# P's high half times V's high and low rows as one matmul of 512 columns, with a PSUM bank per tile of a pair

## The diff under test

In `p_times_v` each tile of a pair gets a PSUM bank of its own, `ps_u[:, t]`. P's high half meets V's high and low rows, which lie side by side, in one matmul of 512 columns: the high product lands in the bank's first half, the low one in its second; P's low half by V's high rows still adds to the first half. The last pair keeps the two matmuls of 256 columns. The rows are now read from PSUM in two instructions for each tile (`value_rows`), at step 2 instead of step 3, the first of which adds the bias that `side_rows` added; `side_rows` adds to that, and `es_rows` writes the result. TensorE's first chunk of a tile waits until `value_rows` has read that tile's bank for the pair before. Not shown: in period 10 and 11 the first pair's calls follow the same order; a small matmul at period 6 writes its two columns to the end of a `ps_q` bank; the last pair's tile t = 1 accumulates in `ps_u[:, 1]` in place of `ps_w`.

```diff
@@ -1085,26 +1086,25 @@
                         pe.wait_ge(*turned(u))
                         if u < LAST:
                             pe.wait_ge(*turned_low(u))
-                        if u == LAST + 1:
-                            pe.wait_ge(s_o11, NPER)
                         if n == 0:
                             pe.wait_ge(s_vlo, (g + 1) * CPG // 2)
                         if g == 0 and t == 0:
                             if n == 0:
                                 pe.wait_ge(s_gev, 5)
                                 pe.wait_ge(s_sidec, 2)
-                            if n >= 2:
-                                pe.wait_ge(s_c1, 2 * (n - 1))
-                    acc = ps_u[:, n % 2, t * D:(t + 1) * D]
-                    if u >= LAST and t:
-                        acc = ps_w[:, 0:D]
-                    opens = kc == 0 and (t == 0 or u >= LAST)
+                        if g == 0 and n >= 1:
+                            pe.wait_ge(s_c1, 2 * (n - 1) + t + 1)
+                    acc = ps_u[:, t, 0:D]
                     end = kc == T - 1
                     turn = p_turned(u)
-                    nc.tensor.matmul(acc, turn[:, 0, j], v_rows[:, kc, 0:D], start=opens, stop=False,
-                                     skip_group_check=True)
-                    nc.tensor.matmul(acc, turn[:, 0, j], v_rows[:, kc, D:2 * D], start=False, stop=False,
-                                     skip_group_check=True)
+                    if n == NP - 1:
+                        nc.tensor.matmul(acc, turn[:, 0, j], v_rows[:, kc, 0:D], start=kc == 0, stop=False,
+                                         skip_group_check=True)
+                        nc.tensor.matmul(acc, turn[:, 0, j], v_rows[:, kc, D:2 * D], start=False, stop=False,
+                                         skip_group_check=True)
+                    else:
+                        nc.tensor.matmul(ps_u[:, t], turn[:, 0, j], v_rows[:, kc], start=kc == 0, stop=False,
+                                         skip_group_check=True)
                     done = nc.tensor.matmul(acc, turn[:, 1, j], v_rows[:, kc, 0:D], start=False, stop=end,
                                             skip_group_check=True)
                     if j == CPG - 1:
...
@@ -1557,48 +1559,51 @@
                     dve.wait_ge(s_w, n + 1)
                     nc.vector.tensor_tensor(wes[:, :], w3[:, :, 1], mu[:, n % 4, :, 1], ALU.mult).then_inc(s_wes, 1)
 
+            def value_rows(n, t):
+
+                dve.wait_ge(s_pv, 2 * NG * n + 2 * NG - 1 + t)
+                dve.wait_ge(s_ru, n + 1)
+                if n >= 1:
+                    dve.wait_ge(s_c2, 2 * (n - 1) + t + 1)
+                nc.vector.scalar_tensor_tensor(r12[:, t], ps_u[:, t, 0:D], r_u[:, t:t + 1], blv_b[:, :], ALU.mult, ALU.add
+                                               ).then_inc(s_c0, 1)
+                dve.wait_ge(s_c0, 2 * n + t + 1)
+                nc.vector.scalar_tensor_tensor(r12[:, t], ps_u[:, t, D:2 * D], r_u[:, t:t + 1], r12[:, t], ALU.mult, ALU.add
+                                               ).then_inc(s_c1, 1)
+
             def side_rows(n, t):
 
-                if n >= 1:
-                    dve.wait_ge(s_c1, 2 * n)
+                dve.wait_ge(s_c1, 2 * n + t + 1)
                 dve.wait_ge(s_w, n + 1)
                 if n == 0:
                     dve.wait_ge(s_gev, 7)
-                nc.vector.scalar_tensor_tensor(r12[:, t], gv_b[:, :], w3[:, t, 0:1], blv_b[:, :], ALU.mult, ALU.add
+                nc.vector.scalar_tensor_tensor(r12[:, t], gv_b[:, :], w3[:, t, 0:1], r12[:, t], ALU.mult, ALU.add
                                                ).then_inc(s_r, 1)
                 dve.wait_ge(s_r, 4 * n + 2 * t + 1)
                 nc.vector.scalar_tensor_tensor(r12[:, t], bev_b[:, :], w3[:, t, 1:2], r12[:, t], ALU.mult, ALU.add
                                                ).then_inc(s_r, 1)
 
-            def local_rows(n):
-                dve.wait_ge(s_pv, 2 * NG * (n + 1))
-                dve.wait_ge(s_ru, n + 1)
+            def keys_t3_low(g):
+                dve.wait_ge(s_t3hi, g + 1)
+                nc.vector.tensor_tensor(plain(g, 0, 1, 1), ps_q[:, g % 2].rearrange("p (j q) -> p j q", q=P),
+                                        plain(g, 0, 1, 0), ALU.subtract).then_inc(s_t3, 1)
+
+            def es_rows(n):
+                dve.wait_ge(s_e, n + 1)
+                if n >= QH:
+                    dve.wait_ge(s_wes, n - QH + 1)
                 if n == NP - 2:
                     dve.wait_ge(s_plo, LAST)
                 elif n >= 1:
                     dve.wait_ge(s_out, 16 * n)
                 for t in range(2):
-                    dve.wait_ge(s_c2, 2 * n + t + 1)
-                    nc.vector.scalar_tensor_tensor(t_rows(n)[:, t], ps_u[:, n % 2, t * D:(t + 1) * D], r_u[:, t:t + 1],
-                                                   r12[:, t], ALU.mult, ALU.add).then_inc(s_c1, 1)
-
-            def keys_t3_low(g):
-                dve.wait_ge(s_t3hi, g + 1)
-                nc.vector.tensor_tensor(plain(g, 0, 1, 1), ps_q[:, g % 2].rearrange("p (j q) -> p j q", q=P),
-                                        plain(g, 0, 1, 0), ALU.subtract).then_inc(s_t3, 1)
-
-            def es_rows(n):
-                dve.wait_ge(s_e, n + 1)
-                if n >= QH:
-                    dve.wait_ge(s_wes, n - QH + 1)
-                for t in range(2):
                     dve.wait_ge(s_r, 4 * n + 2 * t + 2)
                     scale = wes[:, t:t + 1] if n >= QH else w3[:, t, 1:2]
-                    nc.vector.scalar_tensor_tensor(r12[:, t], ps_q[:, t, 0:D], scale, r12[:, t], ALU.mult,
+                    nc.vector.scalar_tensor_tensor(t_rows(n)[:, t], ps_q[:, t, 0:D], scale, r12[:, t], ALU.mult,
                                                    ALU.add).then_inc(s_c2, 1)
 
             def row_top(n):
-                dve.wait_ge(s_c1, 2 * n + 2)
+                dve.wait_ge(s_c2, 2 * n + 2)
                 if n == NP - 2:
                     dve.wait_ge(s_next, 32)
                 else:
...
@@ -1790,14 +1798,14 @@
                         out12(old)
                     if p < NPER:
                         add11(p)
+                    if step == 2 and ended:
+                        value_rows(done, 0)
                     if wino(old):
                         out22(old)
                     if p < NPER:
                         add22(p)
                     if project:
                         q_rows(m)
-                    if step == 2 and ended:
-                        side_rows(done, 0)
                     if step == 3 and (p + 5) // NG < NP and p >= 16:
                         mx_scale((p + 5) // NG)
                     if step == 0 and p >= 12 and p != NPER:
...
@@ -1807,8 +1815,12 @@
                     if p == PC:
                         keys_t3_low(2)
                         keys_t3_low(3)
+                    if step == 2 and ended:
+                        side_rows(done, 0)
                     if wino(old):
                         out21(old)
+                    if step == 2 and ended:
+                        value_rows(done, 1)
                     if p == NPER:
                         row_max(n)
                         row_top(NP - 3)
...
@@ -1826,8 +1838,6 @@
                         row_max(n)
                     if step == 1 and ended:
                         weights(done)
-                    if step == 3 and ended:
-                        local_rows(done)
 
 
             n = NP - 1
```

More of the change, by code:

```diff
@@ L74, in build @@
         ps_pro = ps_u[:, 1]
+        ps_tops = ps_q[:, 1, 2 * D - 2:2 * D]
         ps_norm = ps_x[:, 0, D:D + 1]
@@ L227, in build @@
         s_exp, s_ge, s_phi, s_plo, s_pv = (sem(n) for n in ("s_exp", "s_ge", "s_phi", "s_plo", "s_pv"))
-        s_den, s_w, s_e, s_c1, s_c2, s_r, s_fin = (
-            sem(n) for n in ("s_den", "s_w", "s_e", "s_c1", "s_c2", "s_r", "s_fin"))
+        s_den, s_w, s_e, s_c0, s_c1, s_c2, s_r, s_fin = (
+            sem(n) for n in ("s_den", "s_w", "s_e", "s_c0", "s_c1", "s_c2", "s_r", "s_fin"))
         s_nrm, s_nsum, s_ncl, s_nscale, s_unw, s_mwhi, s_mwlo, s_wvhi, s_wvlo = (
@@ L1116, in keys_t3_sum @@
                     pe.wait_ge(s_qf, PC - 3)
+                    pe.wait_ge(s_ncl, 1)
                 else:
@@ L1301, in _ @@
                     pe.wait_ge(s_nrm, 2)
+                    pe.wait_ge(s_qf, 7)
                     pe.wait_ge(s_vlo, T // 2)
-                    nc.tensor.matmul(ps_u[:, 1, 0:2], ones32[:, :], nrm[:, :], start=True, stop=True).then_inc(s_nsum, 1)
+                    nc.tensor.matmul(ps_tops, ones32[:, :], nrm[:, :], start=True, stop=True).then_inc(s_nsum, 1)
                 n = p // NG + 1
@@ L1421, in weight_scales @@
                 dve.wait_ge(s_nsum, 1)
-                nc.vector.tensor_scalar(ncl[:, :], ps_u[:, 1, 0:2], TINY, 2.0 ** -13, ALU.max, ALU.mult).then_inc(s_ncl, 1)
```

(16 more changed lines are left out.)

## The program it belongs to

```python
h = jnp.maximum(_layernorm(x), 0.0)                      # keys and values come from h
lQ = masked_x @ Wlq;  lK = h @ Wlk;  lV = h @ Wlv + blv
gQ = masked_x @ Wgq;  gK = h_bar @ Wgk;  gV = h_bar @ Wgv + bgv   # h_bar: mean over the rows of h
es = masked_x @ Wes;  eV = masked_x @ Wev + bev
local_scores = jnp.where(adj, lQ @ lK.T * scale, -1e9)
global_scores = gQ @ gK.T * scale
max_score = max(local_scores over a row, global_scores, es)
le, ge, ee = exp(each - max_score)
denom = sum(le) + ge + ee
res = le / denom @ lV + ge / denom * gV + ee / denom * eV
out = x + jnp.maximum(res, masked_x)
```

## Where the time went without the edit

| | |
|---|---|
| time, median of 3 runs | 737.04 us (735.83 to 738.10) |
| span of the profiled execution | 734.2 us |
| TensorE matmul, busy | 722.9 us (98%), 5248 matmuls |
| TensorE weight load, busy | 511.6 us (70%) |
| VectorE busy | 570.9 us (78%), 1352 instructions |
| ScalarE busy | 531.8 us (72%) |
| GpSimd busy | 431.8 us (59%) |
| granted TensorE clock | 1.000 of full speed over the span |
| chain that ended last | TensorE 87%, GpSimd 4%, DMA 3%, issue 2%, VectorE 2%, ScalarE 2% |
| TensorE, 250 to 650 us | busy 100.00 of every 100 us |

### One profiled run, no edit

The page is one execution under the profiler, slowest core; times in us unless marked ns, Lnnn a source line. Parts: engine busy times, 40 slices in busy tenths (PEclk is TensorE's granted clock), DMA queues, the critical chain, the costliest instruction groups (busy, mean ns, idle before and its releaser), DMA issues.

```text
span 734.2 us, 15026 instructions
## 1 busy us (share of the span) xinstructions
PE 722.9 (98%) x5248; PEld 511.6 (70%) x5248; DVE 570.9 (78%) x1352; ACT 531.8 (72%) x705; POOL 431.8 (59%) x298
## 2 busy tenths in 40 slices
PE   8899999999999999999999999999999999999998
PEld 7567566676766776776767777676776777676777
DVE  6887888868787797878887887887878887876644
ACT  5865876776777677777877687678767777677690
POOL 3769689645555564556445555555546555654493
PEclk9999999999999999999999999999999999999999
DMA  7694577869789897987877798889878798887697
GB/s 246 137 180 105 118 164 157 162 144 196 154 179 167 166 178 140 203 154 176 173 170 159 152 202 143 189 158 175 176 167 163 152 208 150 178 166 179 117 173 166
DMA packets 364716, 121.93 MB, mean 166 GB/s; under 512 B 324832, under 2 KB 364640, under 8 KB 364640
## 3 DMA queue, kind: packets, MB, share of 16 engines
q1 hardware_dynamic: 364096, 120.44, 81.4%
q10 hardware_dynamic: 544, 0.52, 0.2%
HBM read 36.57 MB, written 4.19 MB: 56 GB/s over the span
## 4 chain that ended last, share of the span: by engine, by line
PE 87%; POOL 4%; DMA 3%; issue 2%; DVE 2%; ACT 2%; SPq 1%; DVEq 0%; ACTq 0%; POOLq 0%
PE ps_u L1104 14%; PE ps_u L1106 14%; PE ps_u L1108 14%; PE ps_x L1002 7%; PE ps_x L1003 7%; PE ps_x L1001 7%; PE ps_q L928 4%; PE ps_v L1001 4%; PE ps_v L1003 4%; PE ps_v L1002 3%; PE ps_w L1001 2%; PE ps_w L1002 2%; PE ps_w L1003 2%; DMA s<-x 1%; DMA hT<-v_rows 1%
## 5 line engine op out<-in xcount | busy, mean ns | idle before, releaser
L610 POOL TENSOR_TENSOR p_base<-s,p_base 128x1024 f16<-128x1024 f32 x112 | 242.3, 2163 | 227.7 <-ACT p_base L813 222.9
L1104 PE MATMUL ps_u<-v_rows,pT_base 128*128 128x256 f16 x968 | 263.8, 273 | 0.6 <-DMA pT_base<-bias 0.6
L1106 PE MATMUL ps_u<-v_rows,pT_base 128*128 128x256 f16 x968 | 263.9, 273 | 0.0
L1108 PE MATMUL ps_u<-v_rows,pT_base 128*128 128x256 f16 x968 | 263.8, 273 | 0.0
L776 ACT ACTIVATE bias<-adj,big 128x1024 f32<-128x1024 uint8 x127 | 156.4, 1237 | 139.9 <-DVE bmax L1471 131.6
L789 ACT ACTIVATE s<-s,negm,invc 128x1024 f32<-128x1024 f32 x128 | 157.0, 1227 | 6.9 <-DVE negm L1527 6.9
L813 ACT ACTIVATE p_base<-s 128x1024 f16<-128x1024 f32 x122 | 129.0, 1057 | 6.2 <-DMA hW<-p_base 1.1
L1104 PEld LDWEIGHTS ps_u<-v_rows,pT_base 128*128 128x128 f16 x968 | 94.7, 98 | 53.1 <-issue 0.8
L1106 PEld LDWEIGHTS ps_u<-v_rows,pT_base 128*128 128x128 f16 x968 | 94.7, 98 | 52.2
L1471 DVE CUSTOM_DVE_ANT_0 s<-ps_x,bias 128x512 f32<-128x512 f32 x128 | 87.2, 686 | 47.2 <-PE ps_x L1003 43.6
L1108 PEld LDWEIGHTS ps_u<-v_rows,pT_base 128*128 128x128 f16 x968 | 94.7, 98 | 11.0
(11 more groups left out here) (241 smaller groups left out, 1271.8 us busy)
## 6 DMA issues: line engine op xcount, KB each, us to landing
adj<-adj SPq DMA_DIRECT2D x64, 256.0 KB, 3.1
pT_base<-p_base SPq DMA_TRANSPOSE x238, 3.2
s<-x SPq DMA_DIRECT2D x7, 512.0 KB, 4.8
f32q<-mx SPq DMA_DIRECT2D x14, 256.0 KB, 3.7
xm<-x SPq DMA_DIRECT2D x14, 256.0 KB, 3.0
xm<-mx SPq DMA_DIRECT2D x14, 256.0 KB, 3.5
out<-t_sb SPq DMA_DIRECT2D x14, 256.0 KB, 2.5
mxT_f<-mxT SPq DMA_DIRECT2D x4, 256.0 KB, 3.0
```

Of the source, the lines that this page charges most:

```text
L610: nc.gpsimd.tensor_tensor(p_rows(u)[:, 1], s32[:, p % NS, u % 2], p_rows(u)[:, 0], ALU.subtract).then_inc(s_plo, 1)
L1104: nc.tensor.matmul(acc, turn[:, 0, j], v_rows[:, kc, 0:D], start=opens, stop=False, skip_group_check=True)
L1106: nc.tensor.matmul(acc, turn[:, 0, j], v_rows[:, kc, D:2 * D], start=False, stop=False, skip_group_check=True)
L1108: done = nc.tensor.matmul(acc, turn[:, 1, j], v_rows[:, kc, 0:D], start=False, stop=end, skip_group_check=True)
```

## Forecast, written ahead of the run

TensorE, busy 98% of the span, was taken to bound the kernel. From 737.0 us, 2.5 us of saved matmul gaps came off and 1.3 us of waits were added: near 735.8 us, range 733.0 to 739.5.

## Timing with the edit

Change in run time: +1.1%.

The changed kernel takes 746.06 us (median of 4 runs, 744.44 to 748.65) against 737.47 us before: ratio 1.0108, 95% interval 1.0082 to 1.0134. It is 8.6 us slower. Its profiled execution took 744.44 us, with a span of 742.5 us against 734.2 us.

The account below looks back on a forecast made before the run.

Parts of the forecast that it names:

- the matmul saves 2.5 us: TensorE, 15 of 16 pairs of tiles: each merged matmul saves a gap of about 0.0026 us, 960 times, 2.5 us.
- two deadlines: Step 2: tile 0's bank read before the next pair's first chunk; ps_v evicted before its matmul, 0.3 us of slack.
- 0 to 0.2 us lost per pair: Before the matmul at 433.62: ps_v's eviction ends near 433.8 in such a pair, on time in others; 1.3 us in all.
- the 1.9 us of reads: VectorE, period where rows now leave PSUM: all four reads fall there, 1.9 us more, though only 0.95 us more per pair.
- The strongest way to the other side: Matmul after ps_v's eviction: new reads not absorbed, TensorE loses 0.5 us at each of 14 pairs, giving 741.5 us.

Follow-up runs that it names:

- both edits together: Changed kernel with the first pair's weights and first reads earlier, and only the bank's first half read for pairs 2 to 16: 739.02 us, ratio 1.0017.

## Review

### Why the prediction was wrong

The forecast was 735.8 us, in a range of 733.0 to 739.5; it is 746.1. It came from 737.0 us less 2.5 us of matmuls plus 1.3 us of waits. The term that failed is the waits: in place of 1.3 us the profiled execution shows about 10, 2.9 at the first pair and 7.1 at the later ones.

**What holds: the matmul saves 2.5 us.** It was said that merging two matmuls of 256 columns saves no column but one gap of 0.0026 us, 960 times. A period of seven score products and 16 chunks goes from 9.77 to 9.73 us, 16 x 0.0026. (The rounded 0.109 and 0.216 us that the forecast set beside it give 0.002; the finer means below give 0.0026.) The Trainium skill, "TensorE: Matmul & The Clock Gate", section "Wait — 56ns, not 53.3ns?", states such a fixed cost for each matmul at full clock, about 2.5 ns; the traces agree: 0.1092 and 0.2158 us between starts are 256 and 512 columns at 2.4 GHz and 2.5 ns each. The end of the kernel saw none of it: with the wide matmul taken apart again and nothing else undone the kernel took 745.1 us, with it 746.1. The wide matmul is not the loss either.

**What failed first: the first pair was taken for like the others, and was not priced.** The forecast set two deadlines in a typical pair. The dearest single wait stands before the second pair's first chunk, in a stretch with another order of its own: TensorE is 2.8 us idle, as VectorE first forms the first pair's weights, one instruction of which lasts 1.93 us beside GpSimd, evicts two banks, and only then reads the bank that this chunk writes. The kernel before has the same order on VectorE without harm, since its second pair has another bank. With those weights and reads moved earlier the kernel took 742.0 us, 4.1 us less. Only 1.7 us of that are waits in its trace (0.8 us at the first pair, where a wait of 1.2 us opens one period on, and 0.9 later), and about 1.8 us is the granted clock, by the executions' means. The clock may belong to the wait: in three of the four traces with a wait of 2.8 us or more there, the granted clock fell to 1.2 GHz around its end, 1.7 us more. But in the changed kernel's own trace it did not; there it fell in period 4, long before.

**What failed second: 0 to 0.2 us lost per pair, 1.3 us in all.** The forecast held that VectorE's new reads are nearly absorbed before the eviction of ps_v. The place was right, the full stretch where rows now leave PSUM, but not the size. From period 13 to 63 TensorE falls 5.0 us behind although its matmuls are 2.1 us shorter, so it waits 7.1 us. In most pairs the loss is the 0.2 us of the forecast's upper end (0.11 and 0.10 us at two places), every pair and not every other; and in four places 0.8 to 1.6 us are lost at once. The forecast let the side rows wait out less of GpSimd when started later, which was to pay for most of the 1.9 us of reads, and took one pair for all. In six pairs, that one among them, it is so: their four instructions take 4.1 us instead of 5.6. In the others it is not: in the pair at 350 to 358 us they take 5.4 us instead of 5.6, two of them 2.40 and 2.07 us, with the reads added on top, and in each of the last two pairs 2 us more than before. Over the 15 pairs it is 66.2 us instead of 70.3, 0.3 us less per pair. At 350 to 358 us VectorE has no idle time, and TensorE waits 1.6 us. With one of the two reads per tile left out TensorE fell only 0.8 us behind from period 13 to 63, so 4.2 of the 7.1 us are the second read's. Of the 2.9 us that stay, 2.2 are lost in periods 27 and 30; with the wide matmul taken apart and both reads kept it is 0.4 us there, so they seem to hang on when VectorE's work falls. In one of these places two VectorE instructions for two and four numbers last 1.83 and 2.00 us beside GpSimd's in a kernel that has the wait, and 0.17 and 0.16 us ahead of GpSimd's in one that has not; no run shows this cause by itself.

**The main cause** is therefore VectorE's order: reads of PSUM put ahead of work that TensorE needs, in a stretch that has no idle time for them. With the first pair's weights and reads earlier and, for the later pairs, one of the two reads per tile left out, and TensorE's program left alone, the kernel took 739.0 us instead of 746.1: 7.0 of the 8.6 us lost (6.7 by the ratios). In the profiled executions 5.9 us of this are TensorE's waits; about 1.1 us is clock, by the means over all executions (2.4 us lost in the changed kernel, 1.3 here, estimates from the granted clocks). The strongest way to the other side that the forecast named, the reads not absorbed at 0.5 us for each of 14 pairs, is the same mechanism, and its 7 us is near the 7.1 measured. That is in part luck, as the loss is not 0.5 us for each pair: most lose 0.2 us and a few lose 0.8 to 1.6. It was put at 741.5 us, outside the range; the first pair comes on top.

**Open:** whether the clock's part has to do with the change. By the mean granted clocks the changed kernel's four executions lost 2.4 us to it and 26 of the kernel before 0.9 on average, so that about 1.5 of the 8.6 us may be clock. The fall in period 4 stands in two of the four traces with the long wait for the first pair's reads (that of the changed kernel and that with one read left out) and in one of the four without (both edits together), behind the same small matmuls; executions of the kernel before show such a mean clock of 0.995 to 0.998 too, 10 of 26.

### What to carry to other kernels

Before a double buffer is given up to make one matmul out of two, list for each bank who reads it last and where that reader stands in its engine's order, for the first and the last round too, since an order that harmed nobody can now hold up TensorE. What is gained from merging two matmuls with the same weights is one fixed gap, here 0.0026 us each; here four reads of half a microsecond on another engine, where it had no idle time, outweighed 960 such gaps. And where an engine's instructions last from 0.5 to 2.4 us by what runs beside them, one pair is no measure for all: read the slack in the pairs where it is least. Busy shares don't tell: VectorE is 78% busy before and after.

### What the runs showed of the hardware

**Short VectorE instructions that end with GpSimd's.** In the changed kernel's trace the 30 side rows of one line take from 0.47 to 2.20 us, those of the other from 0.48 to 2.40. The 31 of them that last over 0.49 us all end 0.27 to 0.29 us after a GpSimd instruction does. The 60 reads of the same 256 columns from PSUM all lie between 0.468 and 0.485 us, though 44 of them overlap a GpSimd instruction. Instructions for two numbers take from 0.15 to 2.1 us. The GpSimd instructions beside the long side rows mostly take 2.1 us. The Trainium skill, "GPSIMD Engine Reference", section "Specifications", states that GpSimd shares its SBUF interfaces with VectorE, with contention where a VectorE instruction has two SBUF inputs or runs in a 2-port mode. The traces agree: the side rows have two tiles in SBUF as inputs, the reads one, with the other in PSUM, and the reads never last longer. So what a microsecond of other work ahead of the side rows costs is not fixed: a pair's four took 4.1 us in one place and 5.4 in another, by where GpSimd's instruction fell.

**The clock behind a wait.** Four traces have a wait of 2.8 us or more before the second pair's first chunk. In three of them the granted clock fell to 1.2 GHz around its end: 0.4 us before (wait of 3.7 us), 0.4 us after (3.5 us) and 1.2 us after (2.8 us). In the fourth, also 2.8 us, it stayed at 2.4 GHz there. None of the 16 executions of these four kernels had a mean clock above 0.998; of 50 executions of the kernel before and the three kernels with that wait at 1.2 us or less, 24 had 1.000. The Trainium skill, "TensorE: Matmul & The Clock Gate", section "Part 1: The HAM clock gate", says that the clock is at its lower level after an idle stretch, and that for one and the same kernel the moment of the change varies from run to run. The granted clocks here agree: of 26 executions of the kernel before, 15 had 1.000 and 10 had 0.995 to 0.998.
